# Output bias of the dense rows: written into the PSUM banks by VectorE and ScalarE instead of added by bias products and SBUF additions

## The edit

The SBUF additions of quarters 0 and 1 and the bias products of the bO banks go (two bias products remain, for the first group's banks, and the one of the edge bank bE in each group). Instead the bias, broadcast over four tiles from c2_rows, is copied into a bO bank ahead of its four products, which all accumulate onto it (start=False). VectorE makes three of these copies a group (seed), each behind the add_out that emptied that bank, and ScalarE one (for quarter 1), between two normalization tiles.

```diff
--- before.py
+++ after.py
@@ -184,7 +184,7 @@
         s_y = sem("s_y")
         s_ye = sem("s_ye")
         s_y2, s_y3 = sem("s_y2"), sem("s_y3")
-        v_c2 = sem("v_c2")
+        v_seed, a_seed = sem("v_seed"), sem("a_seed")
         s_c2 = sem("s_c2")
         p_hT, p_ea, p_hs, p_hd = sem("p_hT"), sem("p_ea"), sem("p_hs"), sem("p_hd")
         p_pre, p_z, p_m, p_out, p_oute = (sem(n) for n in ("p_pre", "p_z", "p_m", "p_out", "p_oute"))
@@ -227,11 +227,10 @@
 
         W_LOADS = 14 * 16
 
-        def plus_c2(eng, t):
-
-            n = t.shape[1]
-            return eng.tensor_tensor(out=t, in0=t, in1=c2_rows[:, :].rearrange("p (a d) -> p a d", a=1).to_broadcast([P, n, D]),
-                                     op=ALU.add)
+        c2_quad = c2_rows[:, :].rearrange("p (a d) -> p a d", a=1).to_broadcast([P, 4, D])
+
+        def quad_of(bank):
+            return bank[:, :].rearrange("p (a d) -> p a d", a=4)
 
         block = ctx.enter_context(nc.Block())
 
@@ -522,6 +521,9 @@
                 act.wait_ge(p_hd, g + 1)
                 relu_scaled(hdT[:, :], bT[0][:, :]).then_inc(a_hd, 1)
                 norm_tiles(s, k % R, range(T - 2, T - 1))
+                if g > 0:
+                    act.wait_ge(v_out, Q * g)
+                    nc.scalar.activation(quad_of(bO[1]), c2_quad, ACT.Copy).then_inc(a_seed, 1)
                 if more:
                     root(g + 2)
                 norm_tiles(s, k % R, range(T - 1, T))
@@ -695,11 +697,10 @@
                 V_.scalar_tensor_tensor(out=shift[s][:, j], in0=mean[s][:, j], scalar=-1.0, in1=rstd[s][:, j],
                                         op0=ALU.mult, op1=ALU.mult).then_inc(s_ln, 1)
 
-            def with_c2(g, r, piece):
-
-                dve.wait_ge(s_y, (Q - 1) * g + piece // 2 + 1)
-                dve.wait_ge(s_w, W_LOADS)
-                plus_c2(nc.vector, xin[r][:, 2 * piece:2 * piece + 2, :]).then_inc(v_c2, 1)
+            def seed(g, q):
+
+                dve.wait_ge(v_out, Q * g + q - 1)
+                V_.tensor_copy(quad_of(bO[q % 2]), c2_quad).then_inc(v_seed, 1)
 
             def norm_tile(s, r, k):
                 return V_.tensor_scalar(y[s][:, k, :], xin[r][:, k, :], mean[s][:, k:k + 1], rstd[s][:, k:k + 1],
@@ -764,14 +765,10 @@
                 last = V_.scalar_tensor_tensor(out=t, in0=c2_lo[:, half], scalar=ident[0:3, 2:3],
                                                in1=c2_sum2[:, half], op0=ALU.mult, op1=ALU.add)
             last.then_inc(s_c2, 1)
-            for piece in range(2 * QV):
-                with_c2(0, 0, piece)
 
             def add_out(g, r, q):
 
                 dve.wait_ge(p_out, Q * g + q + 1)
-                if q < QV:
-                    dve.wait_ge(v_c2, 2 * QV * g + 2 * q + 2)
                 if q >= 2:
                     dve.wait_ge((s_y2, s_y3)[q - 2], g + 1)
                 o = xin[r][:, 4 * q:4 * q + 4, :].rearrange("p t d -> p (t d)")
@@ -793,6 +790,7 @@
                 add_out(g, k % R, 0)
                 if more:
                     ln_variance(g + 2, 1 - s)
+                seed(g, 2)
 
                 dve.wait_ge(p_m, g + 1)
                 wait(dve, v_run, g)
@@ -816,22 +814,19 @@
                     ln_shift(g + 2, 1 - s)
                     norm(g + 1, (k + 1) % R, 0, 2)
                 add_out(g, k % R, 1)
+                seed(g, 3)
                 if more:
                     norm(g + 1, (k + 1) % R, 1)
-                    with_c2(g + 1, (k + 1) % R, 0)
                     norm(g + 1, (k + 1) % R, 2)
-                    with_c2(g + 1, (k + 1) % R, 1)
                 add_out(g, k % R, 2)
-                if more:
-                    with_c2(g + 1, (k + 1) % R, 2)
                 if not more:
                     add_out(g, k % R, 3)
                 dve.wait_ge(p_oute, g + 1)
                 o = xd[k % R][:, :, :]
                 V_.tensor_tensor(out=o, in0=bE[:, :].rearrange("p (c d) -> p c d", c=C), in1=o, op=ALU.add).then_inc(v_oute, 1)
                 if more:
-                    with_c2(g + 1, (k + 1) % R, 3)
                     add_out(g, k % R, 3)
+                    seed(g, 4)
 
             dve.wait_ge(v_init, 1)
             for g in range(G):
@@ -881,10 +876,10 @@
                     pe.wait_ge(v_init, 2)
                 mm(bank[:, :], ones_b[:, 0:P], c2_parts[:, :, :].rearrange("n a d -> n (a d)"), start=True, stop=False)
 
-            def output(bank, u, biased):
+            def output(bank, u, seeded=True):
 
                 for c in range(4):
-                    last = mm(bank[:, c * D:(c + 1) * D], u[:, c, :], U2[:, :], start=not biased, stop=not biased or c == 3)
+                    last = mm(bank[:, c * D:(c + 1) * D], u[:, c, :], U2[:, :], start=False, stop=c == 3, skip_group_check=seeded)
                 return last
 
             pe.wait_ge(s_idx, 5)
@@ -922,8 +917,11 @@
                 update(g, 1, hT[1])
                 pe.wait_ge(s_ye, 2 * g + 2)
                 transposed(bT[0], [yd[s][:, c, :] for c in range(C)]).then_inc(p_hd, 1)
-                wait(pe, v_out, Q * g)
-                output(bO[0], uT[0], False).then_inc(p_out, 1)
+                if g == 0:
+                    bias(bO[0], g)
+                    bias(bO[1], g)
+                wait(pe, v_seed, 3 * g)
+                output(bO[0], uT[0], g > 0).then_inc(p_out, 1)
                 if isinstance(g, int) and g == 0:
                     pe.wait_ge(s_c2, 8)
                 mm(bM[:, :], vb_parts[:, :], ones_b[:, :], start=True, stop=False)
@@ -935,12 +933,12 @@
                 update(g, 2, hT[0])
                 pe.wait_ge(s_y3, g + 1)
                 transposed(bT[1], quarter(s, 3)).then_inc(p_hT, 1)
-                output(bO[1], uT[1], False).then_inc(p_out, 1)
-                pe.wait_ge(v_out, Q * g + 1)
-                bias(bO[0], g)
+                wait(pe, a_seed, g)
+                output(bO[1], uT[1], g > 0).then_inc(p_out, 1)
+                pe.wait_ge(v_seed, 3 * g + 1)
                 pe.wait_ge(a_u, Q * g + 3)
                 update(g, 3, hT[1])
-                output(bO[0], uT[2], True).then_inc(p_out, 1)
+                output(bO[0], uT[2]).then_inc(p_out, 1)
                 if more:
                     pe.wait_ge(s_y, (Q - 1) * g + 4)
                     transposed(bT[0], quarter(1 - s, 0)).then_inc(p_hT, 1)
@@ -949,14 +947,13 @@
                     wait(pe, v_oute, g)
                     bias(bE, g)
                     pe.wait_ge(a_ue, g + 1)
-                    output(bE, ueT, True).then_inc(p_oute, 1)
+                    output(bE, ueT, False).then_inc(p_oute, 1)
 
                 if more:
                     update_edges()
-                pe.wait_ge(v_out, Q * g + 2)
-                bias(bO[1], g)
+                pe.wait_ge(v_seed, 3 * g + 2)
                 pe.wait_ge(a_u, Q * g + 4)
-                output(bO[1], uT[3], True).then_inc(p_out, 1)
+                output(bO[1], uT[3]).then_inc(p_out, 1)
                 if not more:
                     update_edges()
```

## The program it belongs to

```python
h = relu(layernorm(x))                                   # every node
m_in = concat([h[src], edge_attr_64])                    # every edge, 128 + 64
messages = relu(m_in @ msg_w1 + msg_b1) @ msg_w2 + msg_b2
aggregated = segment_sum(messages, dst)
u = relu(concat([h, aggregated]) @ upd_w1 + upd_b1)
out = x + u @ upd_w2 + upd_b2
```

## The kernel as it stood

| what | value |
|---|---|
| time, median of 3 runs (lowest to highest) | 812.94 us (811.4 to 816.03) |
| time of the profiled execution | 812.64 us |
| its span | 811.0 us |
| granted TensorE clock, mean of the span | 0.987 of full speed |
| PE busy | 749.1 us (92%) |
| DVE busy | 717.1 us (88%) |
| ACT busy | 637.6 us (79%) |
| POOL busy | 588.1 us (73%) |

### One profiled run, no edit

How to read it: one execution, slowest core, us unless ns; L and a number is a source line. 1 busy time by engine, 2 the same in 40 slices (tenths; PEclk the granted TensorE clock), 3 DMA queues, 4 the chain that set the end, 5 groups by cost and what they waited for, 6 DMA issues and landing times.

```text
span 811.0 us, 15723 instructions
## 1 busy us (share of the span) xinstructions
PE 749.1 (92%) x4288; PEld 554.1 (68%) x4337; DVE 717.1 (88%) x2745; ACT 637.6 (79%) x1426; POOL 588.1 (73%) x598
## 2 busy tenths in 40 slices
PE   1399999999999999999999999999999999999991
PEld 1277777777777777777777777766776677677761
DVE  4699999999999999999999899998898989899861
ACT  0388888888888888888888888887888778788870
POOL 1777777777777777777777777777777777777742
PEclk9899999999999999999999999999999999999996
DMA  5436567566566576566566567566656665665521
GB/s 194 130 117 221 180 231 231 191 236 235 187 240 237 187 247 230 191 240 240 192 237 235 184 242 234 192 223 229 211 181 242 231 193 210 230 228 181 191 105 55
DMA packets 75207, 166.01 MB, mean 205 GB/s; under 512 B 39361, under 2 KB 46796, under 8 KB 62708
## 3 DMA queue, kind: packets, MB, share of 16 engines
q1 hardware_dynamic: 54558, 128.46, 44.9%
q0 software_dynamic: 18816, 36.12, 15.1%
q10 hardware_dynamic: 1750, 0.46, 0.2%
HBM read 90.58 MB, written 76.86 MB: 206 GB/s over the span
## 4 chain that ended last, share of the span: by engine, by line
POOL 48%; issue 25%; PE 17%; DMA 4%; DVE 4%; POOLq 0%; ACT 0%; DVEq 0%; SPq 0%
POOL out_dram L396 18%; POOL xs L391 15%; POOL xd L391 15%; PE bO L887 4%; PE bP L875 4%; PE bT L866 3%; DMA xd<-in_x_dram,in_idx 1%; PE bM L931 1%; PE bE L887 1%; PE bP L917 1%; DVE st L561 1%; PE bM L933 1%; PE bP L920 1%; DMA out_dram<-xd,row_idx 1%; DMA out_dram<-xin 1%
## 5 line engine op out<-in xcount | busy, mean ns | idle before, releaser
L391 POOL DMA_INDIRECT xs<-in_x_dram,in_idx x196 | 192.9, 984 | 74.5 <-issue 58.8
L396 POOL DMA_INDIRECT out_dram<-xd,row_idx x192 | 193.3, 1007 | 70.8 <-issue 58.0
L391 POOL DMA_INDIRECT xd<-in_x_dram,in_idx x196 | 196.9, 1005 | 61.0 <-issue 57.9
L887 PEld LDWEIGHTS bO<-U,uT 128*128 128x128 f32 x1568 | 198.1, 192 | 25.4 <-issue 23.4
L887 PE MATMUL bO<-U,uT 128*128 128x128 f32 x1568 | 206.9, 275 | 0.0
L875 PE MATMUL bP<-hT,U1a 128*128 128x512 f32 x392 | 202.7, 599 | 0.0
L453 ACT ACTIVATE y<-xin,shift,rstd 128x128 f32<-128x128 f32 x343 | 158.4, 491 | 0.0
L561 DVE BATCH_NORM_STATS2 st<-xin 128x6 f32<-128x128 f32 x784 | 155.6, 271 | 0.0
L501 ACT ACTIVATE uT<-bP,c 128x512 f32<-128x512 f32 x196 | 133.2, 680 | 20.0 <-PE bP L875 20.0
L778 DVE TENSOR_TENSOR xin<-bO,xin 128x512 f32<-128x512 f32 x196 | 133.4, 680 | 12.4 <-PE bO L887 10.6
L705 DVE TENSOR_SCALAR y<-xin,mean,rstd 128x128 f32<-128x128 f32 x441 | 135.7, 359 | 5.5 <-DVE rstd L684 0.5
(11 more groups left out here) (106 smaller groups left out, 926.9 us busy)
## 6 DMA issues: line engine op xcount, KB each, us to landing
xin<-in_x_dram SPq DMA_DIRECT2D x49, 1024.0 KB
out_dram<-xin SPq DMA_DIRECT2D x48, 1024.0 KB, 4.1
erow_dram<-xd SPq DMA_DIRECT2D x48, 256.0 KB, 4.4
mask<-mask_dram SPq DMA_DIRECT2D x49, 128.0 KB
ea<-in_edge_attr_dram SPq DMA_DIRECT2D x49, 128.0 KB
xs<-in_x_dram,in_idx POOLq DMA_INDIRECT x196
xd<-in_x_dram,in_idx POOLq DMA_INDIRECT x196
out_dram<-xd,row_idx POOLq DMA_INDIRECT x192
```

The lines of the kernel that those rows point to most:

```text
L391: pool.indirect_dma_start(t[:, c, :], None, x, bass.IndirectOffsetOnAxis(in_idx[:, g, n, c:c + 1], 0)).then_inc(s_src[g % R], 16)
L396: pool.indirect_dma_start(out, bass.IndirectOffsetOnAxis(table[:, g, c:c + 1], 0), xd[g % R][:, c, :], None, bounds_check=NODES - 1, oob_i ...
L887: last = mm(bank[:, c * D:(c + 1) * D], u[:, c, :], U2[:, :], start=not biased, stop=not biased or c == 3)
```

## A guess before measuring

GpSimd's indirect DMAs and pauses, 73% of the chain of waits, were taken to bound most of the kernel. 12 us from GpSimd's steps and 2 us from TensorE's products: 812.9 - 14 = 799 us, range 792 to 811.

## Measured

New time over old: 0.9878, so faster.

The kernel after took 802.3 us (median of 4 runs, 802.16 to 804.82) against 813.12 us for the kernel before (median of 4, 811.4 to 816.03): ratio 0.9878, 95% interval 0.9856 to 0.9901. In a second comparison, beside other runs, it took 801.05 against 813.32 us, ratio 0.9871 (0.9812 to 0.9931). The profiled execution took 802.16 us, with a span of 800.5 us.

A forecast was written before the change was run, and what follows sets the result against it.

The forecast's parts named there:

- side effect: GpSimd's gathers: 1.33 us instead of 0.94 where a VectorE SBUF addition falls on their beginning; removing the additions gives 12 us.
- The copies disturb nothing: VectorE's three copies a group, one SBUF input and output in PSUM, should disturb GpSimd little.
- The duration of a copy: On VectorE, a copy should cost no more than add_out's 0.68 us.
- 0.33 us less in each of 36 steps of GpSimd, 12 us: GpSimd's groups from 191.49 to 755.72 us: most of the 0.41 us between 15.67 and 15.26 goes.
- The products of TensorE: Two bias products a group, about 0.21 us each, save time mainly at the start, some eight groups, perhaps 2 us.
- VectorE's extra load: Near 0.6 us more a group on VectorE, which should stay at or under GpSimd's 15.3 us, little to spare.
- The feared loop of 15.8 us a group: Rival: copies stretch the loop of VectorE and TensorE to 15.8 us a group, time 818 us; slower given 0.07.

## Looking back

### Why the prediction was right, and where its sum was off

The forecast was a faster kernel, 799 us with a range of 792 to 811; it took 802.3 us.

**The cause, which held.** The change was said to pay mainly as a side effect: GpSimd, whose DMA instructions and pauses made up 73% of the chain of waits, would no longer be held up by VectorE's additions with two SBUF inputs. This is shown. With the additions alone replaced by statistics of the same length (418 ns) but one SBUF input, the kernel before went from 811.1 to 798.5 us. With a second SBUF input given to VectorE's three copies, the kernel after went from 801 or 802 to 815.8 us. Output and kind of instruction don't explain it: those copies still wrote to PSUM, and VectorE's add_out, a two-input instruction with one of its inputs in PSUM, lay over the beginning of 73 DMA instructions of the kernel before and lengthened none by over 0.06 us. GpSimd's busy time parts the kernels in two, 573 to 576 us with the fast ones and 587 to 589 with the slow:

| kernel | VectorE's instructions for the bias with two SBUF inputs, a group | bias products a group into the output banks | GpSimd (POOL) busy us | time us |
|---|---|---|---|---|
| before | 4 of 256 elements | 2 | 588.1 | 811.1 to 813.3 |
| before, products left out | 4 of 256 | 0 | 589.1 | 814.1 |
| before, statistics for additions | none | 2 | 574.9 | 798.5 |
| before, both | none | 0 | 574.2 | 799.7 |
| after | none | 0 | 575.6 | 801.05 to 802.3 |
| after, copies with two inputs | 3 of 512 | 0 | 586.6 (in its fastest run, 810.55) | 815.8 |
| after, two products more | none | 2 | 573.3 | 797.7 |

The Trainium skill has the rule, GPSIMD Engine Reference, Key points: GpSimd shares its SBUF interfaces with VectorE, with contention where VectorE runs in a two-port mode or has two SBUF inputs. The runs agree, 815.8 us with two SBUF inputs against 801 to 802. The price, in the kernel before: a gather of 0.94 us takes up to 1.40 us where an addition lies over its beginning (620.20 us in the trace).

**The copies disturb nothing, as assumed.** In the kernel after a gather that begins 0.14 us behind a copy takes 0.94 us, and of 70 DMA instructions that a copy's first 0.65 us met none was over 0.06 us longer than the shortest of its kind. The duration of a copy, put at no more than the 0.68 us of add_out, was 0.690 us. The Trainium skill (VectorE: DVE Perf Modes, Why PSUM operands drop a tier) says that an operand in PSUM keeps f32 from the faster two-port mode; the trace agrees, as the copy of 512 elements is no quicker than the add_out of 512.

**The term that was mis-sized: 0.33 us less in each of 36 steps of GpSimd, 12 us.** These steps run from the first gather of group 12 to that of group 48. In the kernel before they began at 191.49 and 755.72 us; here are the same two of the kernel after.

```profile
190.64 0.99 POOL L390 DMA_INDIRECT xs<-in_x_dram,in_idx  x1 [0.30 <-issue]
...
746.37 0.99 POOL L390 DMA_INDIRECT xs<-in_x_dram,in_idx  x1 [0.30 <-issue]
```

The 36 steps took 564.2 us before and 555.7 after: 8.5 us less and not 12, or 0.24 us a step and not 0.33. Two kinds of delay remained. GpSimd waited twice for its own scatters before it refilled their tile (1.06 us at 504.5 and 1.35 us at 674.6 us). And some of its DMA instructions were still lengthened: 13 by over 0.1 us between 60 and 765 us, where 56 had been before. Nine of the 13 began beside VectorE's short instructions for the variance, of 24 elements but also with two SBUF inputs; that these are the cause is argued from their place, as no run took them away. The timeline of the kernel after at such a place, where a gather that takes 0.94 to 0.99 us elsewhere takes 1.20:

```profile
498.36 0.18 DVE L658 TENSOR_TENSOR st_dif<-st 128x24 f32<-128x24 f32 x1
498.46 1.20 POOL L390 DMA_INDIRECT xs<-in_x_dram,in_idx  x1 [0.30 <-issue]
498.46 0.19 DVE L659 SCALAR_TENSOR_TENSOR st_q<-st 128x24 f32<-128x24 f32 x1
498.57 0.19 DVE L661 TENSOR_TENSOR st_sum<-st 128x24 f32<-128x24 f32 x1
```

GpSimd's pace counts in more groups than the chain of waits shows. The chain goes through TensorE for 17 steps in the kernel after and seven before, yet from its fifth group (group 4) to 755 us GpSimd waits only for its own scatters, twice in either kernel; the rest is its pause of 0.30 us between instructions. It begins with a lead and loses it: from its first gather of group 4 to TensorE's bM product of that group there were 39.4 us in the kernel after (67.63, 107.06), and 29.5 at the last group. So what its DMA instructions save in the early groups counts too: from group 4 to group 48 its 44 steps got shorter by 10.0 us (66.95 to 755.72 before, 67.63 to 746.37 after), nearly the whole gain.

**Where the time came from.** The bM product of TensorE dates the groups. The kernel before, then the kernel after, at group 18 and at the last, 48:

```profile
318.12 1.02 PE L931 MATMUL bM<-zT,V 128*128 128x512 f32 x2
...
786.36 1.02 PE L931 MATMUL bM<-zT,V 128*128 128x512 f32 x2
```

```profile
316.35 1.02 PE L929 MATMUL bM<-zT,V 128*128 128x512 f32 x2
...
775.87 1.02 PE L929 MATMUL bM<-zT,V 128*128 128x512 f32 x2
```

Of 786.36 - 775.87 = 10.5 us, 318.12 - 316.35 = 1.8 us were gained up to group 18, where TensorE's loop still runs at its own pace (14.94 us a group against 15.09), and 8.7 us behind it, where GpSimd's pace decides. The forecast had 2 and 12.

**The products of TensorE, forecast as worth 2 us at the start**, are worth nothing in the end: without them alone the kernel before took 814.1 against 811.1 us, and with GpSimd relieved 799.7 against 798.5. They were put at 0.21 us each, two a group, but the loop got shorter by 0.14 us a group with the change, and by 0.21 with the products alone left out. The 1.8 us are an earlier date in the middle of the run, which GpSimd's pace takes back later. That 1.8 is so near the forecast's 2 is luck: the forecast had some eight groups, and the trace has 17 steps of 0.14 us less, 2.4 us, of which 0.67 us had been lost before group 1. TensorE was 92% busy in the kernel before all the same.

**VectorE's extra load, said to fit with little to spare,** did fit: its busy time rose by 18.8 us, and its waits for gathers fell from 18 of 30.1 us in all to 8 of 14.9 us. The feared loop of 15.8 us a group didn't come: it took 14.94.

### What to carry to other kernels

Where an engine's step from group to group is longer than those of the busier engines, that engine sets the pace: here GpSimd at 15.67 us a group, 73% busy, beside a loop of 15.09 us with TensorE at 92%. Look for instructions of it that are longer than their shortest peers (1.40 against 0.94 us) and at what another engine ran at that moment; then move or reshape that other work, even if it costs its own engine more. A saving on the busiest engine may be worth nothing until the slower one is relieved, and nothing afterwards either: two products less a group shortened TensorE's loop by 0.2 us, and the kernel gained from it neither before nor after GpSimd's relief. And where the slower engine begins with a lead and never waits, each of its steps counts in the end, also those made before the chain of waits names it: here 44 steps of GpSimd and not the 26 or 36 of the chain.

### What the runs showed of the hardware that was not expected

- A second SBUF input on VectorE's copies, with output in PSUM and a duration of 704 instead of 690 ns, cost the kernel 14 us. Scatters of 0.98 us took up to 1.56 us. A copy with one SBUF input in the same place, and an add_out with one input in SBUF and one in PSUM, lengthened no DMA instruction by over 0.06 us.
- Beside VectorE instructions of 24 elements and 0.18 us, several in a row with two SBUF inputs, a gather took 1.20 us instead of 0.99. No run took these away, so the cause is argued.
- What counts is what lies at the beginning of GpSimd's instruction. In the kernel before, 46 DMA instructions had an addition of 0.41 us begin between 0.15 us ahead of their start and 0.17 us behind it, and took 0.30 us more on average, the longest 0.46. Where the addition began 0.18 to 0.40 us behind the start (37 cases) they took 0.01 us more on average, at most 0.07.
